# Product-key experts: one-hot products in three 16-bit parts of the weight, codes read from PSUM

## The chip, the cores and the metric

One core of a Trainium2 chip runs the whole program, a chain of nine layers. The metric is the device time of one execution in microseconds, the median of several runs. The profile is one execution taken by the hardware profiler; all its times are from that execution's start.

## What is computed

The change lies in the last layer, a product-key mixture of experts on 32 images of 113 tokens and 256 features. In short:

```
q = (rmsnorm(x) @ w_q.T) -> 8 heads x 2 halves
s1, i1 = top_k(q_first  . keys_first,  8)         # of 64 keys
s2, i2 = top_k(q_second . keys_second, 8)
fs, pk = top_k(s1[:, None] + s2[None, :], 8)      # of the 64 pairs
fi     = (i1 * 64 + i2)[pk]                       # expert 0..4095
hidden = gelu(xn . expert_down[fi]) * relu(fs)
out    = sum over heads and k of hidden * expert_up[fi]
```

The kernel gathers no expert rows. It computes the hidden value of all 4096 experts for every token, builds for every token the weight of every expert (zero for most), multiplies the two, and multiplies the result by all of `expert_up`.

## The kernel before

The layer is `peer` (line 2803). Its 16 steps (`steps`, line 2967) each take a pair of images, 226 columns. Instructions of each engine are written out by hand in queue order; semaphores join the engines.

A step's work, in TensorE's order:
- `hidden(k, i)`, 16 of them (line 2983): 8 load-and-multiply pairs of 32-bit operands each, 226 columns wide, into PSUM banks 1 to 3; ScalarE's `gelu` (line 3080) takes them out.
- after the second of them `codes_turned` (line 2961): three transposes bring the codes of the chosen experts, `codes` of 113 tokens x 3 x 128 chosen pairs, to 128 partitions in bank 7. Code 0 is the row 0 to 127 of the expert, code 1 its column, code 2 the weight `relu(fs)`. ScalarE's `turned_codes` (line 3065) copies them to `codesT` in SBUF.
- from the fourth hidden product on, `weights(k, ch)` (line 2994) after each, 15 chunks of 8 tokens (the last of 1). For each token one product of two one-hot matrices: `hot_rows` (128 chosen pairs x 128 rows) is the stationary operand, `hot_cols` (128 x 64, with the weight in place of the one) is moved. It gives the weight of all 4096 experts for that token in both images. ScalarE's `evacuate` (line 3073) takes it to `weight`.
- then the mean and variance of the layer norm for a later step, `similarities` for the next step, and 128 pairs of the up projection (line 3057), beside which VectorE's `best_experts` (line 2884) finds the next step's codes.

The one-hot matrices are made in a ring of 3 buffers (`HB`). VectorE's `one_hot(k, ch)` (line 3125) waits for the turned codes at chunk 0 and for the product three chunks back, then compares `ramp` with code 0 (line 3132, 1024 elements a partition) and with code 1 (line 3135, 512 elements). GpSimd waits for the second compare and multiplies it in place by code 2 (line 3119). TensorE waits for both.

In step 0 the hidden products all come before the chunks.

Of the kernel before, what the change touches and what calls it, by code (L numbers as in the profile page):

```python
# [16 lines left out]
P = 128  # L17
# [2785 lines left out]
def peer(nc, h, c, wq, keys_t, down_t, up, norm_w, out):  # L2803
# [9 lines left out]
    with Stage(nc, "peer_out") as so, Stage(nc, "peer") as st:  # L2813
# [11 lines left out]
        xn = st.sbuf("xn", [P, DK, PT])  # L2825
        names = ("sq2", "ms_mm", "log2_done", "rms_done", "xn_done", "sim_mm", "top_done", "idx_done", "pair_done", "best_done", "at_done",
                 "split_done", "hit_done", "mul_done", "sel_done", "u_done", "bits_done", "code_done", "t_done", "ct_done",
                 "hid_mm", "gelu_done", "rows_done", "hot_done", "cols_done", "g_mm", "evac_done", "wgt_done", "up_mm", "res_done")
        s = {x: st.sem(x) for x in names}

        def pair_cols(g):
# [41 lines left out]
        i2u, odd = (st.sbuf(x, [N, PB * CH], U32) for x in ("i2u", "odd"))  # L2873
        half_ = st.sbuf("half", [N, PB * CH], U32)
        codes = st.sbuf("codes", [N, 3, PB * CH])
        codesT = st.sbuf("codesT", [P, 3, N])
        HB = 3
        hot_rows = st.sbuf("hot_rows", [P, HB, CHUNK, P])
        hot_cols = st.sbuf("hot_cols", [P, HB, CHUNK, PB * EB])
        J = 2  # L2880
        HU = EB // J
        NC = len(CHUNKS)
# [84 lines left out]
        def steps(backs, fronts, afters):  # L2967

            with nc.Block(no_gpsimd_drain=True) as block:
# [11 lines left out]
                @block.tensor  # L2981
                def _(pe):
                    def hidden(k, i):
                        if i >= 3:
                            pe.wait_ge(s["gelu_done"], k * HU + i - 2)
                        elif k:
                            pe.wait_ge(s["idx_done"], (k + 1) * PB * SETS)
                        for jj in range(J):
                            for m in range(DK):
                                mm = nc.tensor.matmul(ps[1 + i % 3][:, jj * PT:(jj + 1) * PT], down[:, m, i * J + jj, :],  # L2990
                                                      xn[:, m, :], start=(m == 0), stop=(m == DK - 1))
                        mm.then_inc(s["hid_mm"], 1)

                    def weights(k, ch):
                        at = k * NC + ch
                        pe.wait_ge(s["rows_done"], at + 1)
                        pe.wait_ge(s["cols_done"], at + 1)
                        if ch >= HB:
                            pe.wait_ge(s["evac_done"], at - HB + 1)
                        elif k == 0 or ch == 0:  # L3000
                            pe.wait_ge(s["idx_done"], (k + 1) * PB * SETS)
                        else:
                            pe.wait_ge(s["res_done"], (k - 1) * DK + ch)
                        for t in range(CHUNKS[ch][1]):
                            mm = nc.tensor.matmul(ps[4 + ch % HB][:, t * PB * EB:(t + 1) * PB * EB], hot_rows[:, at % HB, t, :],  # L3005
                                                  hot_cols[:, at % HB, t, :], start=True, stop=True)
                        mm.then_inc(s["g_mm"], 1)

                    def keyed(m):

                        for half in range(2):
                            for j in range(SETS // 2):
                                i = half * SETS // 2 + j
                                mm = nc.tensor.matmul(ps[1 + 2 * m + half][:, j * KEYS:(j + 1) * KEYS],  # L3014
                                                      w_q[:, i, m * P:(m + 1) * P], keys[:, i, :], start=True, stop=True)
                            mm.then_inc(kq_mm, 1)

                    norm.tensor_mean(nc, pe, c["ones"], lambda m: h[:, m, pair_cols(0)])
                    norm.tensor_var(nc, pe, c["ones"], 1)
                    second_moment(pe, 0)  # L3020
                    pe.wait_ge(s["log2_done"], 1)
                    norm.tensor_mean(nc, pe, c["ones"], lambda m: h[:, m, pair_cols(1)])
                    pe.wait_ge(loaded, 48)
                    keyed(0)
                    norm.tensor_var(nc, pe, c["ones"], 2)
                    keyed(1)
                    second_moment(pe, 1)
                    similarities(pe, 0)
                    pe.wait_ge(big_in, 32)
                    for i in range(HU - KEPT):  # L3030
                        hidden(0, i)
                    codes_turned(pe, 0)
                    for i in range(HU - KEPT, HU):
                        hidden(0, i)
                    for k in range(len(backs)):
                        for i in range(HU if k else 0):
                            hidden(k, i)
                            if i == 1:
                                codes_turned(pe, k)
                            if 0 <= i - LAG < NC:  # L3040
                                weights(k, i - LAG)
                        for ch in range(HU - LAG if k else 0, NC):
                            weights(k, ch)
                        if afters[k] is not None:
                            pe.wait_ge(s["log2_done"], k + 2)
                            norm.tensor_mean(nc, pe, c["ones"], lambda m: h[:, m, afters[k]])
                        pe.wait_ge(s["gelu_done"], (k + 1) * HU)
                        pe.wait_ge(s["evac_done"], (k + 1) * NC)
                        if fronts[k] is not None:
                            similarities(pe, k + 1)  # L3050
                        if afters[k] is not None:
                            norm.tensor_var(nc, pe, c["ones"], k + 3)
                        for m in range(DK):
                            for j in range(EB):
                                if m == 0 and j % J == 0:
                                    pe.wait_ge(s["wgt_done"], k * HU + j // J + 1)
                                mm = nc.tensor.matmul(ps[5 + m][:, 0:PT], w_up[:, j, m * P:(m + 1) * P], hid[:, j, :],  # L3057
                                                      start=(j == 0), stop=(j == EB - 1))
                            mm.then_inc(s["up_mm"], 1)
                            if afters[k] is not None and m == 0:  # L3060
                                second_moment(pe, k + 2)

                @block.scalar
                def _(act):
                    def turned_codes(k):
                        act.wait_ge(s["t_done"], k + 1)
                        if k:
                            act.wait_ge(s["rows_done"], k * NC)
                            act.wait_ge(s["cols_done"], k * NC)
                        nc.scalar.activation(codesT[:, :, :].rearrange("p a n -> p (a n)"), ps[7][:, 0:3 * N], ACT.Copy)\  # L3070
                            .then_inc(s["ct_done"], 1)

                    def evacuate(k, ch):
                        t0, n = CHUNKS[ch]
# [35 lines left out]
                @block.gpsimd  # L3110
                def _(pool):
                    nc.gpsimd.iota(ramp[:, :], pattern=[[1, P]], base=0, channel_multiplier=0,
                                   allow_small_or_imprecise_dtypes=True).then_inc(set_, 1)
                    nc.gpsimd.memset(eps6[:, :], 1e-6).then_inc(set_, 1)
                    for k in range(len(backs)):
                        for ch, (t0, n) in enumerate(CHUNKS):
                            at = k * NC + ch
                            pool.wait_ge(s["hot_done"], at + 1)
                            nc.gpsimd.tensor_tensor(hot_cols[:, at % HB, 0:n, :], hot_cols[:, at % HB, 0:n, :],  # L3119
                                                    codesT[:, 2, t0:t0 + n].unsqueeze(2).to_broadcast([P, n, PB * EB]), ALU.mult)\  # L3120
                                .then_inc(s["cols_done"], 1)

                @block.vector
                def _(dve):
                    def one_hot(k, ch):
                        t0, n = CHUNKS[ch]
                        at = k * NC + ch
                        if ch == 0:
                            dve.wait_ge(s["ct_done"], k + 1)
                        if at >= HB:  # L3130
                            dve.wait_ge(s["g_mm"], at - HB + 1)
                        nc.vector.tensor_tensor(hot_rows[:, at % HB, 0:n, :], ramp[:, :].unsqueeze(1).to_broadcast([P, n, P]),  # L3132
                                                codesT[:, 0, t0:t0 + n].unsqueeze(2).to_broadcast([P, n, P]), ALU.is_equal)\
                            .then_inc(s["rows_done"], 1)
                        nc.vector.tensor_tensor(hot_cols[:, at % HB, 0:n, :], ramp[:, 0:PB * EB].unsqueeze(1).to_broadcast([P, n, PB * EB]),  # L3135
                                                codesT[:, 1, t0:t0 + n].unsqueeze(2).to_broadcast([P, n, PB * EB]), ALU.is_equal)\
                            .then_inc(s["hot_done"], 1)

                    norm.vector_centre(nc, dve, h[:, :, pair_cols(0)], 1)
                    norm.vector_scale(nc, dve, 1)  # L3140
# [173 lines left out]
```

## Time and profile before

| | |
|---|---|
| median of 3 runs | 5416.93 us (5414.80 to 5419.12) |
| profiled execution | 5420.56 us, span 5418.8 us |
| mean granted TensorE clock | 0.933 of 2.4 GHz |
| the layer's steps | about 4049 to 5419 us, 4910.08 to 4995.65 us is a settled step |

The page gives the busy time of each engine and the costliest groups of instructions. PE is TensorE's multiply, PEld its weight load, DVE VectorE, ACT ScalarE, POOL GpSimd. A row of the timeline merges neighbouring instructions of one line; in square brackets stands how long the engine was idle before it and what ended that.

### The profile page before, as it was taken

What the parts mean: (1) busy time and instruction counts of PE and PEld (TensorE: products, weight loads), DVE (VectorE), ACT (ScalarE), POOL (GpSimd) and SP (SyncE); (2) the same over time, 40 slices, a digit from 0 to 9 for tenths busy, and PEclk for the clock granted to TensorE, in tenths of its full rate; (3) what the DMA queues carried; (4) which work ended last, traced back from release to release, by engine and by line L of the source; (5) the groups of instructions that cost most, each with busy time, mean ns of one, the idle gap of its engine ahead of it and who ended that gap; (6) DMA issues with size and microseconds to landing.
All of it is one profiled execution on the core that took longest, in us unless ns stands there. A gap on an engine that the chain in (4) does not pass through costs nothing. (4 is left out here: it accounts for less than half of the span.)

```text
span 5418.8 us, 60637 instructions
## 1 busy us (share of the span) xinstructions
PE 4772.4 (88%) x20536; PEld 3161.5 (58%) x20536; DVE 3604.7 (67%) x7115; ACT 2141.6 (40%) x3993; POOL 2361.0 (44%) x1446
## 2 busy tenths in 40 slices
PE   7888899588888888888869998969989999999999
PEld 4555477333333333333325467934469999999998
DVE  4664222498889888998874232148856877778776
ACT  3664111255555555555532232346632222232221
POOL 3441400599999989999970000002212212122221
PEclk8998999699999989899988998979988999999999
DMA  1003233322222222222220005710020000000000
GB/s 69 1 1 108 74 118 106 99 73 69 70 69 69 69 63 69 69 69 70 69 61 0 6 1 206 280 37 1 1 82 3 4 3 4 4 3 4 3 4 4
DMA packets 153092, 286.93 MB, mean 53 GB/s; under 512 B 24441, under 2 KB 135024, under 8 KB 144206
## 3 DMA queue, kind: packets, MB, share of 16 engines
q1 hardware_dynamic: 144926, 263.59, 15.2%
q0 software_dynamic: 6656, 14.04, 0.8%
q10 hardware_dynamic: 1200, 5.42, 0.3%
q8 instruction: 164, 2.69, 0.2%
q14 instruction: 146, 1.20, 0.1%
HBM read 252.33 MB, written 33.42 MB: 53 GB/s over the span
## 5 line engine op out<-in xcount | busy, mean ns | idle before, releaser
L1507 PE MATMUL ssm_ps<-ssm_hc,net_ident 128*128 128x452 f32 x2048 | 961.0, 596 | 191.8 <-DVE ssm_hc L1764 109.9
L1686 POOL TENSOR_TENSOR ssm_dBu<-ssm_du,ssm_bc 128x904 f32<-128x904 f32 x512 | 1065.9, 2106 | 15.6 <-DMA ssm_bc<-ssm_rows 13.3
L1605 ACT ACTIVATE ssm_ps<-ssm_step,ssm_decay 128x448 f32<-128x448 f32 x1024 | 647.2, 636 | 661.6 <-DVE ssm_ps L1754 430.9
L1507 PEld LDWEIGHTS ssm_ps<-ssm_hc,net_ident 128*128 128x128 f32 x2048 | 391.8, 204 | 727.3 <-issue 343.7
L3119 POOL TENSOR_TENSOR peer_hot_cols<-peer_hot_cols,peer_codesT 128x512 f32<-128x512 f32 (+1 forms) x240 | 296.5, 1235 | 1093.1 <-DVE peer_hot_cols L3135 1093.1
L1754 DVE TENSOR_TENSOR_SCAN ssm_ps<-ssm_ps,ssm_dBu 128x452 f32<-128x452 f32 x512 | 565.2, 1104 | 130.3 <-ACT ssm_ps L1605 44.9
L1754 DVE TENSOR_TENSOR_SCAN ssm_hs<-ssm_ps,ssm_dBu 128x452 f32<-128x452 f32 x512 | 551.5, 1077 | 57.5 <-ACT ssm_ps L1605 34.3
L1695 POOL TENSOR_TENSOR ssm_hc<-ssm_hs,ssm_bc 128x904 f32<-128x904 f32 x256 | 539.0, 2106 | 75.5 <-DVE ssm_hs L1754 75.2
L3005 PEld LDWEIGHTS peer_ps<-peer_hot_cols,peer_hot_rows 128*128 128x128 f32 x3616 | 453.1, 199 | 30.7 <-DVE peer_hot_rows L3132 28.0
L3005 PE MATMUL peer_ps<-peer_hot_cols,peer_hot_rows 128*128 128x64 f32 x3616 | 446.4, 280 | 24.4 <-DVE peer_hot_rows L3132 23.2
L3132 DVE TENSOR_TENSOR peer_hot_rows<-peer_ramp,peer_codesT 128x1024 f32<-128x1024 f32 (+1 forms) x240 | 287.0, 1196 | 229.3 <-PE peer_ps L3005 216.3
L2990 PE MATMUL peer_ps<-peer_xn,peer_down 128*128 128x226 f32 x2048 | 437.8, 359 | 0.0
L3057 PE MATMUL peer_ps<-peer_hid,peer_up 128*128 128x226 f32 x2048 | 398.1, 354 | 1.5 <-DVE peer_hid L3165 1.5
L3057 PEld LDWEIGHTS peer_ps<-peer_hid,peer_up 128*128 128x128 f32 x2048 | 388.7, 190 | 6.4 <-issue 2.1
L2990 PEld LDWEIGHTS peer_ps<-peer_xn,peer_down 128*128 128x128 f32 x2048 | 374.3, 190 | 3.5 <-issue 0.5
L3082 ACT ACTIVATE peer_hid<-peer_ps 128x452 f32<-128x452 f32 x256 | 140.1, 547 | 434.0 <-PE peer_ps L2990 434.0
L1764 DVE TENSOR_TENSOR ssm_hc<-ssm_ps,ssm_bc 128x452 f32<-128x452 f32 x512 | 308.7, 603 | 0.0
L3076 ACT ACTIVATE peer_weight<-peer_ps 128x512 f32<-128x512 f32 (+1 forms) x240 | 144.3, 609 | 312.9 <-PE peer_ps L3005 312.9
L2609 POOL TENSOR_TENSOR rw_act<-rw_act 128x452 f32<-128x452 f32 x64 | 78.7, 1240 | 338.2 <-ACT rw_act L2487 338.2
L1557 PE MATMUL ssm_ps<-ssm_ln_out,ssm_w_in 128*128 128x452 f32 x256 | 138.5, 672 | 89.4 <-DVE ssm_conv L1773 89.0
L3135 DVE TENSOR_TENSOR peer_hot_cols<-peer_ramp,peer_codesT 128x512 f32<-128x512 f32 (+1 forms) x240 | 210.0, 875 | 0.0
L497 POOL TENSOR_TENSOR at_ex<-at_ex,at_rs 113x452 f32<-113x452 f32 x128 | 120.2, 939 | 200.7 <-DVE at_rs L566 195.2
(419 smaller groups left out, 7735.4 us busy)
## 6 DMA issues: line engine op xcount, KB each, us to landing
ssm_bc<-ssm_rows SPq DMA_DIRECT2D x256, 452.0 KB, 3.6
ex_w<-in_l_ffn_w SPq DMA_DIRECT2D x64, 1024.0 KB, 6.7
moe_w_gu<-in_moe_gate_up SPq DMA_DIRECT2D x16, 704.0 KB
slots_in<-rt_zeros SPq DMA_DIRECT2D x17, 640.0 KB, 8.6
moe_rows_in<-slots_in SPq DMA_DIRECT2D x16, 512.0 KB
slots_out<-xp_rows_out SPq DMA_DIRECT2D x16, 512.0 KB
moe_w_dn<-in_moe_down SPq DMA_DIRECT2D x16, 384.0 KB
peer_down<-in_peer_down_t SPq DMA_DIRECT2D x1, 4096.0 KB, 17.6
```

Of the source, the lines that this page charges most:

```text
L1507: nc.tensor.matmul(Y_BANK[j][:, 0:GT], c["ident"][:, :], hc[:, q % 2, j, :], start=False, stop=(n == S - 1))\
L1605: nc.scalar.activation(rows(dA(i % 2))[:, :, lo:lo + N - 1], rows(step[hf.d][:, j, :])[:, :, lo:lo + N - 1], ACT.Exp, scale=decay[hf.d][:, ...
L1686: nc.gpsimd.tensor_tensor(dBu[:, q % 2, j:j + 2, :], du[hf.d][:, j:j + 2, :], bc[:, q % RING, 0:1, :].to_broadcast([P, 2, GT]), ALU.mult). ...
L1695: nc.gpsimd.tensor_tensor(hc[:, q % 2, 0:2, :], hs[:, q % 2, :, :], bc[:, q % RING, 1:2, :].to_broadcast([P, 2, GT]), ALU.mult).then_inc(s ...
L1754: nc.vector.tensor_tensor_scan(flow(state, hf.d), flow(dA(i % 2), hf.d), flow(dBu[:, q % 2, j, :], hf.d), 0.0, ALU.mult, ALU.add).then_inc ...
L1764: nc.vector.tensor_tensor(hc[:, q % 2, j, :], HS_BANK[:, 0:GT], bc[:, q % RING, 1, :], ALU.mult)\
L2990: mm = nc.tensor.matmul(ps[1 + i % 3][:, jj * PT:(jj + 1) * PT], down[:, m, i * J + jj, :], xn[:, m, :], start=(m == 0), stop=(m == DK - 1))
L3005: mm = nc.tensor.matmul(ps[4 + ch % HB][:, t * PB * EB:(t + 1) * PB * EB], hot_rows[:, at % HB, t, :], hot_cols[:, at % HB, t, :], start=T ...
L3057: mm = nc.tensor.matmul(ps[5 + m][:, 0:PT], w_up[:, j, m * P:(m + 1) * P], hid[:, j, :], start=(j == 0), stop=(j == EB - 1))
L3119: nc.gpsimd.tensor_tensor(hot_cols[:, at % HB, 0:n, :], hot_cols[:, at % HB, 0:n, :], codesT[:, 2, t0:t0 + n].unsqueeze(2).to_broadcast([P ...
L3132: nc.vector.tensor_tensor(hot_rows[:, at % HB, 0:n, :], ramp[:, :].unsqueeze(1).to_broadcast([P, n, P]), codesT[:, 0, t0:t0 + n].unsqueeze ...
L3135: nc.vector.tensor_tensor(hot_cols[:, at % HB, 0:n, :], ramp[:, 0:PB * EB].unsqueeze(1).to_broadcast([P, n, PB * EB]), codesT[:, 1, t0:t0 ...
```

## The change

The weight is split into a sum of three 16-bit parts: `parts[:, 0]` is its rounding to 16 bits, `parts[:, 1]` the rounding of what is left, `parts[:, 2]` the rest. A one-hot matrix of 16 bits is exact, so the product with the full weight is the sum of three 16-bit products in PSUM. VectorE makes the first part's matrix itself (`lead_done`), GpSimd the other two in one instruction of twice the size. The row and column codes stay in bank 7, where VectorE reads them; the first part, widened again, is written there too (`LEAD`) by ScalarE. GpSimd cannot read PSUM, so ScalarE also brings the weight to SBUF (`value`).

```diff
-        codesT = st.sbuf("codesT", [P, 3, N])
+        value = st.sbuf("value", [P, N])
+        rest = st.sbuf("rest", [P, N])
+        parts = st.sbuf("parts", [P, 3, N], BF16)
+        codesT, LEAD = ps[7][:, 0:2 * N].rearrange("p (a n) -> p a n", n=N), ps[7][:, 3 * N:4 * N]
         HB = 3
-        hot_rows = st.sbuf("hot_rows", [P, HB, CHUNK, P])
-        hot_cols = st.sbuf("hot_cols", [P, HB, CHUNK, PB * EB])
+        hot_rows = st.sbuf("hot_rows", [P, HB, CHUNK, P], BF16)
+        hot_cols = st.sbuf("hot_cols", [P, HB, CHUNK, PB * EB], BF16)
+        hot_parts = st.sbuf("hot_parts", [P, HB, 3, CHUNK, PB * EB], BF16)
...
                         pe.wait_ge(s["rows_done"], at + 1)
+                        pe.wait_ge(s["lead_done"], at + 1)
                         pe.wait_ge(s["cols_done"], at + 1)
...
                         for t in range(CHUNKS[ch][1]):
-                            mm = nc.tensor.matmul(ps[4 + ch % HB][:, t * PB * EB:(t + 1) * PB * EB], hot_rows[:, at % HB, t, :],
-                                                  hot_cols[:, at % HB, t, :], start=True, stop=True)
+                            for i in range(3):
+                                mm = nc.tensor.matmul(ps[4 + ch % HB][:, t * PB * EB:(t + 1) * PB * EB], hot_rows[:, at % HB, t, :],
+                                                      hot_parts[:, at % HB, i, t, :], start=(i == 0), stop=(i == 2))
...
                     def turned_codes(k):
                         act.wait_ge(s["t_done"], k + 1)
                         if k:
-                            act.wait_ge(s["rows_done"], k * NC)
+                            act.wait_ge(s["lead_done"], k * NC)
                             act.wait_ge(s["cols_done"], k * NC)
-                        nc.scalar.activation(codesT[:, :, :].rearrange("p a n -> p (a n)"), ps[7][:, 0:3 * N], ACT.Copy)\
-                            .then_inc(s["ct_done"], 1)
+                        nc.scalar.activation(parts[:, 0, :], ps[7][:, 2 * N:3 * N], ACT.Copy).then_inc(s["ct_done"], 1)
+                        nc.scalar.activation(value[:, :], ps[7][:, 2 * N:3 * N], ACT.Copy).then_inc(s["ct_done"], 1)
+                        act.wait_ge(s["ct_done"], 3 * k + 1)
+                        nc.scalar.activation(LEAD, parts[:, 0, :], ACT.Copy).then_inc(s["ct_done"], 1)
...
                     for k in range(len(backs)):
+                        pool.wait_ge(s["ct_done"], 3 * k + 2)
+                        if k:
+                            pool.wait_ge(s["cols_done"], k * NC)
+                        nc.gpsimd.tensor_tensor(rest[:, :], value[:, :], parts[:, 0, :], ALU.subtract).then_inc(s["rest_done"], 1)
+                        pool.wait_ge(s["rest_done"], k + 1)
+                        nc.gpsimd.tensor_copy(parts[:, 1, :], rest[:, :]).then_inc(s["part_done"], 1)
+                        pool.wait_ge(s["part_done"], 2 * k + 1)
+                        nc.gpsimd.tensor_tensor(parts[:, 2, :], rest[:, :], parts[:, 1, :], ALU.subtract).then_inc(s["part_done"], 1)
+                        pool.wait_ge(s["part_done"], 2 * k + 2)
                         for ch, (t0, n) in enumerate(CHUNKS):
                             at = k * NC + ch
                             pool.wait_ge(s["hot_done"], at + 1)
-                            nc.gpsimd.tensor_tensor(hot_cols[:, at % HB, 0:n, :], hot_cols[:, at % HB, 0:n, :],
-                                                    codesT[:, 2, t0:t0 + n].unsqueeze(2).to_broadcast([P, n, PB * EB]), ALU.mult)\
+                            if at >= HB:
+                                pool.wait_ge(s["g_mm"], at - HB + 1)
+                            nc.gpsimd.tensor_tensor(hot_parts[:, at % HB, 1:3, 0:n, :],
+                                                    hot_cols[:, at % HB, 0:n, :].unsqueeze(1).to_broadcast([P, 2, n, PB * EB]),
+                                                    parts[:, 1:3, t0:t0 + n].unsqueeze(3).to_broadcast([P, 2, n, PB * EB]), ALU.mult)\
                                 .then_inc(s["cols_done"], 1)
...
                         if ch == 0:
-                            dve.wait_ge(s["ct_done"], k + 1)
+                            dve.wait_ge(s["ct_done"], 3 * k + 3)
                         if at >= HB:
                             dve.wait_ge(s["g_mm"], at - HB + 1)
+                            dve.wait_ge(s["cols_done"], at - HB + 1)
...
+                        dve.wait_ge(s["hot_done"], at + 1)
+                        nc.vector.tensor_tensor(hot_parts[:, at % HB, 0, 0:n, :], hot_cols[:, at % HB, 0:n, :],
+                                                LEAD[:, t0:t0 + n].unsqueeze(2).to_broadcast([P, n, PB * EB]), ALU.mult)\
+                            .then_inc(s["lead_done"], 1)
```

## Rows read from the trace of the kernel before

**Rows 1.** The page's busy line: busy us, share of the span, instructions.

```profile
PE 4772.4 (88%) x20536; PEld 3161.5 (58%) x20536; DVE 3604.7 (67%) x7115; ACT 2141.6 (40%) x3993; POOL 2361.0 (44%) x1446
```

**Rows 2.** Stretch, us; busy PE, PEld, DVE, ACT, POOL; clock; DMA: layer, one step.

```profile
4102.00:5378.00 1276.00, 1252.10 (x7621) 1175.25 (x7620) 991.66 (x3188) 343.37 (x586) 276.44 (x223) 1.00 0.01 4
...
4910.08:4915.32 5.24, 3.71 (x21) 3.29 (x19) 4.45 (x6) 1.99 (x4) 1.96 (x1) 1.00 0.13 44
4915.32:4958.99 43.67, 43.64 (x323) 43.49 (x323) 26.52 (x29) 14.84 (x26) 16.62 (x14) 1.00 0.00 1
4958.99:4995.65 36.66, 36.66 (x173) 32.14 (x173) 35.42 (x180) 6.70 (x11) 0.00 (x0) 1.00 0.00 1
```

**Rows 3.** Timeline of a settled chunk: start, us, engine, line.

```profile
4930.37 1.45 PEld L2990 LDWEIGHTS peer_ps<-peer_xn,peer_down 128*128 128x128 f32 x8
...
4930.63 1.22 DVE L3132 TENSOR_TENSOR peer_hot_rows<-peer_ramp,peer_codesT 128x1024 f32<-128x1024 f32 x1 [1.45 <-PE peer_ps L3005]
4931.77 0.68 DVE L3135 TENSOR_TENSOR peer_hot_cols<-peer_ramp,peer_codesT 128x512 f32<-128x512 f32 x1
4931.82 1.94 PEld L3005 LDWEIGHTS peer_ps<-peer_hot_cols,peer_hot_rows 128*128 128x128 f32 x16
...
4932.53 1.04 POOL L3119 TENSOR_TENSOR peer_hot_cols<-peer_hot_cols,peer_codesT 128x512 f32<-128x512 f32 x1 [2.23 <-DVE peer_hot_cols L3135]
4933.69 1.45 PEld L2990 LDWEIGHTS peer_ps<-peer_xn,peer_down 128*128 128x128 f32 x8
```

**Rows 4.** Multiplies and weight loads in long runs (timeline); loads by line (mean ns).

```profile
471.68 1.67 PE L911 MATMUL moe_ps<-rt_w_r,rt_normed 128*113 128x16 f32 x16
...
658.40 0.20 PEld L1236 LDWEIGHTS moe_ps<-net_ident,moe_rows_in 53*128 53x128 f32 x2 [0.17 <-issue]
...
3318.46 3.74 PE L2172 MATMUL ex_ps<-ex_xs,ex_w 128*128 128x113 f32 x32
3322.04 3.74 PE L2185 MATMUL ex_ps<-ex_hid,ex_w 128*128 128x113 f32 x32
...
4967.34 12.24 PEld L3057 LDWEIGHTS peer_ps<-peer_hid,peer_up 128*128 128x128 f32 x64
...
L3005 PEld LDWEIGHTS peer_ps<-peer_hot_cols,peer_hot_rows 128*128 128x128 f32 x3616 | 453.1, 199 | 30.7 <-DVE peer_hot_rows L3132 28.0 <-issue 1.7
...
L2964 PEld LDWEIGHTS peer_ps<-net_ident,peer_codes 113*128 113x128 f32 x48 | 5.9, 140 | 3.0 <-DVE peer_codes L2942 2.2
```

**Rows 5.** VectorE and GpSimd products: grouped (mean ns), then by line (ns min/median/max).

```profile
L3165 DVE TENSOR_TENSOR peer_hid<-peer_hid,peer_weight 128x452 f32<-128x452 f32 x256 | 139.5, 625 | 9.2 <-ACT peer_weight L3076 9.2
...
L3119 POOL TENSOR_TENSOR peer_hot_cols<-peer_hot_cols,peer_codesT 128x64 f32<-128x64 f32 x16 | 4.8, 302 | 14.1 <-DVE peer_hot_cols L3135 14.1
...
L1764 DVE TENSOR_TENSOR ssm_hc<-ssm_ps,ssm_bc x512: 600/602/629, 1078.9 to 2805.2; 128x452 f32<-128x452 f32 x171
...
L1686 POOL TENSOR_TENSOR ssm_dBu<-ssm_du,ssm_bc x512: 2080/2103/2158, 1072.7 to 2799.1; 128x904 f32<-128x904 f32 x171
```

**Rows 6.** Timeline of the start of a step.

```profile
4910.91 0.45 ACT L3070 ACTIVATE peer_codesT<-peer_ps 128x339 f32<-128x339 f32 x1
4911.39 1.23 DVE L3132 TENSOR_TENSOR peer_hot_rows<-peer_ramp,peer_codesT 128x1024 f32<-128x1024 f32 x1 [0.79 <-ACT peer_codesT L3070]
...
4913.30 1.96 POOL L3119 TENSOR_TENSOR peer_hot_cols<-peer_hot_cols,peer_codesT 128x512 f32<-128x512 f32 x1 [44.23 <-DVE peer_hot_cols L3135]
...
4914.27 1.53 DVE L3135 TENSOR_TENSOR peer_hot_cols<-peer_ramp,peer_codesT 128x512 f32<-128x512 f32 x1
4915.32 1.86 PEld L3005 LDWEIGHTS peer_ps<-peer_hot_cols,peer_hot_rows 128*128 128x128 f32 x16 [1.88 <-DVE peer_hot_rows L3132]
```

**Rows 7.** ScalarE's activations grouped by line and shape: busy us, mean ns.

```profile
L1605 ACT ACTIVATE ssm_ps<-ssm_step,ssm_decay 128x448 f32<-128x448 f32 x1024 | 647.2, 636 | 661.6 <-DVE ssm_ps L1754 430.9 <-DVE ssm_hs L1754 193.1 <-DVE ssm_ps L1826 21.9
L3082 ACT ACTIVATE peer_hid<-peer_ps 128x452 f32<-128x452 f32 x256 | 140.1, 547 | 434.0 <-PE peer_ps L2990 434.0
```

**Rows 8.** Busy time in the chunks of step 0, columns as in the second group.

```profile
4053.69:4100.33 46.64, 45.40 (x228) 45.18 (x227) 26.21 (x29) 8.96 (x15) 16.76 (x14) 0.55 0.00 1
```

More of the change, by code:

```diff
@@ L2827, in peer @@
                  "split_done", "hit_done", "mul_done", "sel_done", "u_done", "bits_done", "code_done", "t_done", "ct_done",
-                 "hid_mm", "gelu_done", "rows_done", "hot_done", "cols_done", "g_mm", "evac_done", "wgt_done", "up_mm", "res_done")
+                 "hid_mm", "gelu_done", "rows_done", "hot_done", "lead_done", "rest_done", "part_done", "cols_done", "g_mm", "evac_done", "wgt_done", "up_mm", "res_done")
         s = {x: st.sem(x) for x in names}
```

## Prediction

> **What bounds the kernel now.** I read the page's busy line first: TensorE is busy 88% of the span, VectorE 67%, GpSimd 44% [rows 1]. An average over nine layers says little of one, so I cut the last layer, the product-key experts, by stage. From 4102 to 5378 us TensorE is busy 1252 of 1276 us at the full granted clock, level 2.4 GHz [rows 2]. One of the 16 steps takes 85.57 us, the sum of three stretches: 5.24 us from the transposes of the codes to the first one-hot product, 43.67 us of one-hot products interleaved with hidden products, 36.66 us for the rest [rows 2]. In the second TensorE is busy 43.64 us and the weight-load row 43.49: it is dense, and only the array's work counts there. In the first it is idle for 1.53 us. The timeline says for whom: 1.88 us on the weight-load row, put down to VectorE's tile, but GpSimd's product of chunk 0 (4913.30 + 1.96) is what ends just before the load at 4915.32 [rows 6].
>
> The timeline of a settled chunk shows the rhythm [rows 3]: every 3.315 us (4930.37 to 4933.69) 8 loads of the hidden product and 16 of the one-hot product. VectorE's two compares take 1.14 us from start to start and 0.68 us, and before them it idles 1.45 us; GpSimd's product takes 1.04 us and idles 2.23.
>
> **What sets the price of a one-hot product.** 113 products a step appear as 226 load-and-multiply pairs: two for each 32-bit product. In long runs a pair with 128 weight columns comes every 112 ns (32 pairs from 3318.46 to 3322.04) when 113 columns are moved past it, and one with 113 weight columns in at most 1.67/16 = 104 ns with only 16 moved [rows 4]. So the pair costs its weight load and the multiply hides below it. With 226 columns moved the multiply decides: 12.24/64 = 191 ns [rows 4]. Check, for 64 columns: 8 x 191 + 16 x 112 = 3.32 us, the chunk above. A step has 226 x 0.112 = 25.3 us of one-hot pairs.
>
> **The change, part by part.**
>
> *Three 16-bit pairs for two 32-bit ones.* 339 pairs a step in place of 226. No 16-bit load is in this trace, so I bound it. Upper end: it costs what the 32-bit load costs, 112 ns. Nearest row: transposes are single-pass (48 instructions for 16 x 3), and their load of 128 32-bit columns takes 140 ns instead of 199; two in a row, with only 53 columns moved, finish in 0.20 us, so they are some 0.20 - 0.14 = 60 ns apart [rows 4]. A 32-bit product in two instructions whose load is twice that of one pass fits this: one pass is 112/2 = 56 ns. Lower end: the multiply itself, 64 columns in one pass; 191 ns for 226 columns in two passes gives 191 x 64/452 = 27 ns. I take 56 ns. Then 339 x 0.056 = 19.0 us, a gain of 6.3 us a step.
>
> The Trainium skill, TensorE: Matmul & The Clock Gate, section LDWEIGHTS (loading the stationary operand), gives a load as columns divided by 1.2, 107 ns for 128 columns whatever the type. The trace agrees for 32-bit loads (112 ns a pair); taken for 16 bits too, it speaks against this change, and the result is the rival "no cheaper load" below. The same page, section Weight-path perf modes, says that loads of 128 columns of a type other than 32-bit float get a fast path, measured at about twice the speed: by that, an estimate of 107/2 = 53 ns, the sum is the one I take.
>
> *VectorE.* It gains a third operation a chunk, the lead product, 512 elements. Its compares now read the codes from PSUM. A product of 452 columns takes 602 ns with a PSUM operand and 625 from SBUF alone [rows 5]: PSUM costs nothing that these rows show, and I add 0.03 us an operation. So 1.17 us to the second compare, 0.72 until that has ended (the new wait on its own result lets nothing overlap) with 0.04 for the semaphore, 0.63 for the lead product: 2.56 us a chunk against 1.82. It had 1.45 us idle in 3.315. The new chunk on TensorE is 8 x 0.191 + 24 x 0.056 = 2.87 us, so VectorE is hidden with 0.3 us to spare; behind its new waits (own result, GpSimd's product three chunks back) only its next compares are queued, and TensorE wants those later.
>
> *GpSimd.* Its product grows from 512 to 1024 elements. 64 elements take 0.30 us, 512 take 1.04: 1.65 ns an element, so 1.04 + 0.84 = 1.88 us [rows 3, 5]. The dearer row is 904 elements of full operands at 2.10 us, 2.4 us for 1024 [rows 5]. I take 2.1. That is below 2.87 if it isn't blocked. Today it is at the start of each step: while VectorE reads two SBUF operands the 1.04 us product takes 1.96 and the compare that overlaps it 1.53 instead of 0.68 [rows 3, 6]. With the codes in PSUM each VectorE operation in the loop reads one SBUF operand. For such operations the selective-scan layer has the row: 512 GpSimd products between 2080 and 2158 ns, beside VectorE products with one PSUM operand that stay between 600 and 629 [rows 5]. So the blocking goes.
>
> *The start of a step.* ScalarE turns the codes in three activations instead of one of 0.45 us [rows 6]: two of 113 columns out of PSUM, some 0.25 us each (452 columns take 547 ns and 339 take 0.45 us, so 0.9 ns a column [rows 6, 7]), and one from SBUF to PSUM, 0.09 us dearer by 636 against 547 ns [rows 7]; about 0.85 us with the wait, so VectorE starts 0.4 us later. Behind the wait of the third is a gelu that TensorE needs one hidden product later, covered. From there 1.17 + 0.72 + 2.1 + two semaphores of 0.06 = 4.1 us to TensorE's first one-hot product, against 4911.39 to 4915.32 = 3.93 today [rows 6]: there the gain of the lifted blocking is spent by the longer product. GpSimd's three small operations on the codes (113 columns, 0.4 us each by the 302 ns of 64 columns [rows 5]) end before the second compare does: hidden. Its new wait for the one-hot product three chunks back ends long before its turn; only its own product is queued behind it. TensorE's new wait for the lead product ends before that for GpSimd's. Sum: 0.5 us more idle a step; bounds 0 (ScalarE's operations overlap) and 1.0 (2.4 us product, slow small operations).
>
> *Nothing else moves.* Later parts of a step start from TensorE's products and keep their distances; no DMA is touched.
>
> **Sum.** A step gains 6.3 - 0.5 = 5.8 us; 15 steps 87 us. Step 0 ran at a mean granted clock of 0.55, mostly the 1.2 GHz level, 46.64 us for 226 pairs [rows 8], 206 ns each; 339 at 103 ns would be 35 us, but 15 chunks of VectorE at 2.56 hold it at 38: 8.5 us. Together 95.5 us. The profiled execution took 5420.6 us, 0.07% above the median 5416.9: 5420.6 - 95.5 = 5325, on the median's footing 5322. Forecast: 5322 us. With the load 3 ns to either side of the 56 and 60 ns above, 53 to 63, and the start between 0 and 1.0 us, a step gains 7.3 to 2.9 us: 5298 to 5370.
>
> **Rivals.**
>
> *Faster: the load falls below about 45 ns.* Then TensorE's chunk is under 1.53 + 24 x 0.045 = 2.6 us and VectorE sets the pace. Phase: 13 chunks of 2.6 plus about 1 us, 34.8 instead of 43.6 us; minus 0.5: 8.3 us a step, 133 us: 5284; at 2.5 us a chunk 5265. For it: the multiply alone needs 27 ns. Against it: no load of 128 columns here is closer than about 60 ns to its neighbour. Chance 0.2.
>
> *Slower: a 16-bit load is no cheaper.* 339 x 0.112 = 38.0 us, 12.7 more a step, plus 0.5; step 0 23 us: 15 x 13.2 + 23 = 221 us: 5638. It decides from (25.3 - 0.5)/339 = 73 ns on. For it: every non-transpose load of 128 columns here is 32-bit and costs this. Against: the transposes' loads. Chance 0.08.
>
> *Slower: GpSimd becomes the bound.* No 16-bit GpSimd product is in the trace. From about 3.3 us a chunk (3.2 ns an element) the change loses; at 4 ns, 13 x 4.1 + 2 - 43.6 = 11.7 us a step: 5604. Against: 1.65 to 2.33 ns in all its 32-bit rows, and unblocked ones. Chance 0.08.
>
> *The change doesn't pay though it works:* load between 68 and 75 ns, within 11 us of before. Chance 0.04.
>
> **How the numbers follow.** Forecast case 0.60, faster 0.20, no change 0.04, slower 0.16. 0.2%, 11 us, is about what a measurement of this kernel can tell from no change. The range takes the forecast's bounds and the faster rival whole, and a little of the ground between 63 and 68 ns: 5265 to 5380.
>
> **What the changed profile would show.** Right: 339 one-hot loads a step, 56 to 60 ns apart; chunk about 2.87 us with TensorE dense and VectorE idle about 0.3 us in it; GpSimd's product 1.9 to 2.4 us, never stretched; compares never 1.53; first product 0.5 us later after the transposes. Faster rival: idle TensorE before every chunk, released by VectorE or GpSimd. No cheaper load: loads 112 ns apart, chunk 4.2 us, TensorE dense. GpSimd rival: product over 2.9 us and TensorE waiting for it each chunk. A half clock in the loop would undo the sum as well.

## The result, and the profile after

The changed kernel takes 5243.2 us (median, 5241.1 to 5248.1) beside 5418.4 for the kernel before: a ratio of 0.9678, 95% interval 0.9668 to 0.9689, 175 us less. The forecast was 5322, the range 5265 to 5380: the sign was right, the gain nearly twice as large and 22 us beyond the range. The profiled execution took 5246.7 us, 173.8 less than that of before.

The page's busy line and the first lines of its chain of waits, answering to [rows 1]:

```profile
PE 4559.0 (87%) x22344; PEld 2900.3 (55%) x22344; DVE 3692.8 (70%) x7355; ACT 2144.3 (41%) x4025; POOL 2515.6 (48%) x1494
...
PE 12%; POOL 8%; issue 3%; DVE 1%; ACT 0%; POOLq 0%; ACTq 0%; DVEq 0%
POOL peer_hot_parts L3138 8%; PE peer_ps L3063 8%; PE peer_ps L2961 2%; PE peer_ps L2994 1%; DVE peer_hot_rows L3153 0%; PE peer_ps L107 0%; PE peer_ps L3011 0%; PE peer_ps L113 0%; PE peer_ps L2837 0%; PE peer_ps L3020 0%; DVE peer_idx L2899 0%; ACT peer_parts L3076 0%; POOLq L3137 0%; DVE peer_top L2895 0%; DVE peer_at L2912 0%
```

The stretches of a settled step, cut as in [rows 2] (busy PE, PEld, DVE, ACT, POOL; clock; DMA), and the chunks of step 0, as in [rows 8]:

```profile
4500.04:4505.56 5.52, 3.71 (x21) 3.29 (x20) 4.45 (x7) 2.12 (x6) 2.96 (x4) 1.00 0.12 42
4505.56:4538.22 32.66, 31.04 (x436) 27.32 (x436) 31.84 (x43) 14.81 (x25) 25.22 (x14) 1.00 0.01 2
4538.22:4575.00 36.78, 36.78 (x176) 32.15 (x173) 35.54 (x180) 6.75 (x11) 0.00 (x0) 1.00 0.00 1
...
4054.34:4087.59 33.25, 18.98 (x340) 17.38 (x340) 31.84 (x43) 8.66 (x14) 25.21 (x14) 0.57 0.01 1
```

A step is 74.96 us, 10.6 less than before: 11.0 from the chunks, 0.3 given back at the start and 0.1 in the rest. Step 0's chunks give 13.4. 15 x 10.6 + 13.4 = 172 us, all but 2 us of the difference.

A settled chunk in the timeline, answering to [rows 3]:

```profile
4518.46 1.45 PEld L2994 LDWEIGHTS peer_ps<-peer_xn,peer_down 128*128 128x128 f32 x8
...
4518.64 1.22 DVE L3153 TENSOR_TENSOR peer_hot_rows<-peer_ramp,peer_ps 128x1024 bf16<-128x1024 f32 x1
...
4519.77 0.68 DVE L3156 TENSOR_TENSOR peer_hot_cols<-peer_ramp,peer_ps 128x512 bf16<-128x512 f32 x1
4520.21 0.77 PEld L3011 LDWEIGHTS peer_ps<-peer_hot_parts,peer_hot_rows 128*128 128x128 bf16 x24 [0.29 <-DVE peer_hot_rows L3153]
...
4520.49 0.69 DVE L3160 TENSOR_TENSOR peer_hot_parts<-peer_hot_cols,peer_ps 128x512 bf16<-128x512 bf16 x1
4520.53 1.90 POOL L3138 TENSOR_TENSOR peer_hot_parts<-peer_hot_cols,peer_parts 128x1024 bf16<-128x1024 bf16 x1 [0.55 <-DVE peer_hot_cols L3156]
4520.90 1.45 PEld L2994 LDWEIGHTS peer_ps<-peer_xn,peer_down 128*128 128x128 f32 x8
4520.93 1.78 PE L2994 MATMUL peer_ps<-peer_xn,peer_down 128*128 128x226 f32 x8
4521.09 1.21 DVE L3153 TENSOR_TENSOR peer_hot_rows<-peer_ramp,peer_ps 128x1024 bf16<-128x1024 f32 x1
```

24 one-hot loads fit into 0.69 us (4520.21 to 4520.90), 29 ns apart, and TensorE now waits 0.29 us in each chunk. VectorE shows no idle time: 4518.64 to 4521.09 is 2.45 us. GpSimd idles 0.55 us a chunk and waits for VectorE. The chain nevertheless names GpSimd with 8%: it follows the last link of a handover, and GpSimd's product is that link (the one begun at 4518.08 ends at 4519.98, behind VectorE's lead product and just before the loads at 4520.21, although their row names VectorE's tile).

```profile
4518.04 0.69 DVE L3160 TENSOR_TENSOR peer_hot_parts<-peer_hot_cols,peer_ps 128x512 bf16<-128x512 bf16 x1
4518.08 1.90 POOL L3138 TENSOR_TENSOR peer_hot_parts<-peer_hot_cols,peer_parts 128x1024 bf16<-128x1024 bf16 x1 [0.55 <-DVE peer_hot_cols L3156]
```

Five of the settled steps hold a stretch of 3.4 us at half clock among their chunks and take 74.95 us all the same. In the step from 4799.86 us it is this one:

```profile
4806.58:4810.00 3.42, 3.42 (x29) 2.98 (x28) 3.39 (x5) 0.91 (x2) 2.87 (x2) 0.50 0.00 0
```

Behind it TensorE catches up without waiting, at 2.31 us a chunk (its hidden loads start at 4810.03, 4812.35 and 4814.66), while VectorE keeps its 2.45.

The start of a step, answering to [rows 6]:

```profile
4800.69 0.26 ACT L3076 ACTIVATE peer_parts<-peer_ps 128x113 bf16<-128x113 f32 x1
...
4800.99 0.28 ACT L3079 ACTIVATE peer_ps<-peer_parts 128x113 f32<-128x113 bf16 x1
...
4801.30 1.22 DVE L3153 TENSOR_TENSOR peer_hot_rows<-peer_ramp,peer_ps 128x1024 bf16<-128x1024 f32 x1 [1.03 <-ACT peer_ps L3079]
...
4802.01 0.39 POOL L3131 TENSOR_TENSOR peer_parts<-peer_rest,peer_parts 128x113 bf16<-128x113 f32 x1
...
4803.26 1.90 POOL L3138 TENSOR_TENSOR peer_hot_parts<-peer_hot_cols,peer_parts 128x1024 bf16<-128x1024 bf16 x1 [0.86 <-POOL peer_parts L3131]
...
4805.38 0.77 PEld L3011 LDWEIGHTS peer_ps<-peer_hot_parts,peer_hot_rows 128*128 128x128 bf16 x24 [2.16 <-DVE peer_hot_rows L3153]
```

### The profile page after: what moved, and what is told of

Its sections match the earlier page's. It is cut to its first block and busy times, and to the rows that moved or that the text cites. A ratio compares the mean times of both kernels' runs of the same rounds, so it can differ in the third digit from the quotient of the medians.

```text
span 5245.0 us, 65288 instructions
## 1 busy us (share of the span) xinstructions
PE 4559.0 (87%) x22344; PEld 2900.3 (55%) x22344; DVE 3692.8 (70%) x7355; ACT 2144.3 (41%) x4025; POOL 2515.6 (48%) x1494
## 3 DMA queue, kind: packets, MB, share of 16 engines
q14 instruction: 151, 1.24, 0.1%
## 5 line engine op out<-in xcount | busy, mean ns | idle before, releaser
L3138 POOL TENSOR_TENSOR peer_hot_parts<-peer_hot_cols,peer_parts 128x1024 bf16<-128x1024 bf16 (+1 forms) x240 | 433.9, 1811 | 127.1 <-DVE peer_hot_cols L3156 114.2
L3153 DVE TENSOR_TENSOR peer_hot_rows<-peer_ramp,peer_ps 128x1024 bf16<-128x1024 f32 (+1 forms) x240 | 276.6, 1152 | 16.2 <-ACT peer_ps L3079 16.2
L3011 PE MATMUL peer_ps<-peer_hot_parts,peer_hot_rows 128*128 128x64 bf16 x5424 | 203.6, 196 | 65.5 <-POOL peer_hot_parts L3138 65.4
L3011 PEld LDWEIGHTS peer_ps<-peer_hot_parts,peer_hot_rows 128*128 128x128 bf16 x5424 | 186.6, 100 | 115.6 <-DVE peer_hot_rows L3153 80.2
```

Of the source, the lines that this page charges most:

```text
L3138: nc.gpsimd.tensor_tensor(hot_parts[:, at % HB, 1:3, 0:n, :], hot_cols[:, at % HB, 0:n, :].unsqueeze(1).to_broadcast([P, 2, n, PB * EB]), ...
```

## The experiments

Theory: a 16-bit pair costs 29 ns, about what I had estimated for its 64-column multiply (27 ns), so VectorE's three operations set the pace. The rivals: GpSimd sets it; or the codes in PSUM carry the gain.

**What does a pair cost?** First 127 instead of 128 loaded columns, for two of the three parts:

```diff
                             for i in range(3):
-                                mm = nc.tensor.matmul(ps[4 + ch % HB][:, t * PB * EB:(t + 1) * PB * EB], hot_rows[:, at % HB, t, :],
+                                r = P - 1 if i else P
+                                mm = nc.tensor.matmul(ps[4 + ch % HB][0:r, t * PB * EB:(t + 1) * PB * EB], hot_rows[:, at % HB, t, 0:r],
```

> The changed kernel with 127 instead of 128 columns loaded for the second and third part (row 127 of the experts keeps only the first part). 16 of a chunk's 24 pairs are touched. Theory (a cheap load is a matter of 16 bits and full 128 columns): these pairs go up. At the 56 ns of my forecast TensorE's chunk is 1.45 + 0.29 + 16 x 0.056 = 2.64 us, 0.19 over VectorE's 2.45: about 5285. At the 112 ns of the 32-bit pair it is 3.53 us: about 5470. Rival (any 16-bit load is cheap): pairs stay 29 ns apart, 5243.

Measured 5303.3 us, ratio 0.9789 (0.9772 to 0.9805). Two rows of its timeline, the hidden loads of two chunks, and the one-hot loads with 127 columns grouped (busy us, mean ns); the last row is that of all one-hot loads, with 128 columns, in the changed kernel:

```profile
4855.82 1.45 PEld L2994 LDWEIGHTS peer_ps<-peer_xn,peer_down 128*128 128x128 f32 x8
...
4858.62 1.45 PEld L2994 LDWEIGHTS peer_ps<-peer_xn,peer_down 128*128 128x128 f32 x8
...
L3012 PEld LDWEIGHTS peer_ps<-peer_hot_parts,peer_hot_rows 128*127 128x127 bf16 x3616 | 289.6, 144 | 17.2 <-issue 0.4
...
L3011 PEld LDWEIGHTS peer_ps<-peer_hot_parts,peer_hot_rows 128*128 128x128 bf16 x5424 | 186.6, 100 | 115.6 <-DVE peer_hot_rows L3153 80.2 <-issue 29.7
```

The chunk is 2.80 us and TensorE dense. Without waiting its chunk is 2.31 us in the changed kernel (above, and below in the kernel that starts early), so 16 pairs became 0.49 us dearer: 29 + 0.49/16 = 60 ns. One column fewer doubles the price and takes the load's own row from 100 to 144 ns. So the cheap pair is a matter of the full 128 columns, and the dearer price is about my 56 ns (the time is 18 us above the 5285 that I had expected for it). Whether the 29 ns that are left are the multiply's or still the load's isn't shown: no run moves another number of columns.

Next, the three products of every token twice:

```diff
-                            for i in range(3):
+                            for i in (0, 1, 2, 0, 1, 2):
```

> The changed kernel with TensorE doing the three products of every token twice (the second three overwrite the first), 48 pairs a chunk. Theory (a pair costs its multiply, 29 to 36 ns): TensorE's chunk goes from 2.31 to 3.0 to 3.17 us and TensorE sets the pace, 8 to 10 us a step more: 5360 to 5400. If a pair cost 56 ns, as I forecast: 1.45 + 48 x 0.056 = 4.14 us a chunk, about 5600. Rival (GpSimd sets the pace and TensorE has room for all of it): 5243.

Measured 5339.2 us, ratio 0.9855 (0.9838 to 0.9871), less than I had expected. Its timeline:

```profile
4880.48 1.45 PEld L2994 LDWEIGHTS peer_ps<-peer_xn,peer_down 128*128 128x128 f32 x8
...
4881.93 1.63 PEld L3011 LDWEIGHTS peer_ps<-peer_hot_parts,peer_hot_rows 128*128 128x128 bf16 x48
...
4883.49 1.45 PEld L2994 LDWEIGHTS peer_ps<-peer_xn,peer_down 128*128 128x128 f32 x8
```

Chunk 3.01 us: 24 more pairs cost 3.01 - 2.31 = 0.70 us, 29 ns each. Of that 0.14 us went into the room that TensorE had below VectorE's 2.45; the other 0.56, in some 12 chunks, makes 6.5 us a step. The 36 ns of my upper end came from the busy time of 24 multiplies (0.86 us), which includes the tail of the last one.

Last, 127 columns for all three parts, which puts my forecast's price back:

```diff
-                                mm = nc.tensor.matmul(ps[4 + ch % HB][:, t * PB * EB:(t + 1) * PB * EB], hot_rows[:, at % HB, t, :],
+                                mm = nc.tensor.matmul(ps[4 + ch % HB][0:P - 1, t * PB * EB:(t + 1) * PB * EB], hot_rows[:, at % HB, t, 0:P - 1],
...
```

ScalarE then takes out 127 rows, and GpSimd clears `weight` once beforehand.

> The changed kernel with 127 of 128 columns loaded for all three parts, so that every one-hot pair costs the 58 ns that the pairs with 127 columns showed, about the price of my forecast (the weights of expert row 127 stay zero). Theory (the price of the pair is the step of the forecast that failed): TensorE's chunk is 2.80 us, as with two parts of 127 columns, plus 8 x 0.028 = 3.03 us, dense, 3.2 us a step over 5303: about 5353 us, near the forecast's 5322 and inside its range. Rival (other steps of the forecast failed as well and cancelled): outside 5300 to 5380.

Measured 5364.6 us, ratio 0.9904 (0.9887 to 0.9920), inside the forecast's range and 12 us over what I expected. Its settled chunks come every 3.00 us: (3.00 - 2.31)/24 = 29 ns more a pair, 58. Most steps take 81.3 or 82.9 us: the dearer ones, and two of 84.5, hold stretches of 3.4 us at half clock, some 18 us in all in the profiled execution (5358.6 us).

**Who sets the pace?** VectorE's lead product taken away (and the first part with it):

```diff
-                        pe.wait_ge(s["lead_done"], at + 1)
...
-                            for i in range(3):
+                            for i in (1, 2):
...
-                        dve.wait_ge(s["hot_done"], at + 1)
-                        nc.vector.tensor_tensor(hot_parts[:, at % HB, 0, 0:n, :], hot_cols[:, at % HB, 0:n, :],
...
```

> The changed kernel without VectorE's lead product (the first part is left out; GpSimd's two parts and TensorE's two products of them stay). Theory (VectorE sets the pace): VectorE's chunk falls to 1.13 + 0.68 = 1.82 us, and the next bounds are GpSimd's 1.90 and TensorE's 1.45 + 16 x 0.029 = 1.92: chunk 1.95 us, 7 us a step: about 5138. Rival (GpSimd sets the pace): GpSimd's work is as before, so 5235 to 5243.

Measured 5132.8 us, ratio 0.9471 (0.9456 to 0.9487): VectorE it was. (TensorE has 8 pairs a chunk less here as well; the next run, with 16 less, shows that this alone leaves the pace as it is.) In the timeline TensorE is dense at 2.08 us a chunk (I had summed 1.95; a step still falls by 6.7 us, and step 0, which I had left out, by 7.5), and GpSimd's 1.90 fits in:

```profile
4747.53 1.45 PEld L2994 LDWEIGHTS peer_ps<-peer_xn,peer_down 128*128 128x128 f32 x8
...
4749.61 1.07 PEld L2994 LDWEIGHTS peer_ps<-peer_xn,peer_down 128*128 128x128 f32 x6
...
4749.66 1.90 POOL L3137 TENSOR_TENSOR peer_hot_parts<-peer_hot_cols,peer_parts 128x1024 bf16<-128x1024 bf16 x1 [0.17 <-DVE peer_hot_cols L3155]
```

Then the converse, the lead part alone; GpSimd multiplies 8 elements:

```diff
-                            for i in range(3):
+                            for i in range(1):
...
-                            nc.gpsimd.tensor_tensor(hot_parts[:, at % HB, 1:3, 0:n, :],
+                            nc.gpsimd.tensor_tensor(hot_parts[:, at % HB, 1, 0:1, 0:8],
...
```

> The changed kernel with the lead part alone: the second and third part are left out (GpSimd multiplies 8 elements a chunk instead of 1024, TensorE does one product of three). Theory (VectorE's three operations set the pace): the chunk stays 2.45 us and only the lag of GpSimd's product behind VectorE goes, at the first product of a step and at the last, 1.4 us a step: about 5222 us. Rival (GpSimd sets the pace, as its share in the chain of waits suggests): the chunk falls towards TensorE's 1.7 us, 8 us a step: about 5120.

Measured 5244.0 us, ratio 0.9676 (0.9660 to 0.9692): no change, where I expected 21 us less. GpSimd doesn't set the pace: VectorE's chunk stays 2.45 us, and the chunks end 1.4 us earlier after the step's transposes (4833.08 - 4796.38 = 36.70 us, for 4837.97 - 4799.86 = 38.11). But what follows took that back:

```profile
4830.00:4834.20 4.20, 1.78 (x22) 1.51 (x20) 3.52 (x9) 2.07 (x5) 0.40 (x2) 1.00 0.00 0
4834.20:4837.70 3.50, 3.50 (x5) 1.25 (x4) 3.50 (x7) 1.27 (x2) 0.00 (x0) 0.51 0.02 7
4837.70:4841.20 3.50, 3.50 (x9) 1.42 (x8) 3.50 (x8) 0.00 (x0) 0.00 (x0) 1.00 0.00 0
```

TensorE was busy 1.78 of the 4.20 us before, then the granted clock is at 1.2 GHz for 3.4 us, and the similarities get through 5 multiplies in a stretch where the next one of equal length holds 9. To see whether that is all, TensorE does the lead product three times:

```diff
-                            for i in range(1):
+                            for i in (0, 0, 0):
```

> The kernel with the lead part alone, but with TensorE doing the lead product of every token three times (each overwrites the one before), as many products as the changed kernel; GpSimd's product and the other two parts stay left out. With the lead part alone the chunks ended 1.4 us earlier in a step, but after them the granted clock was at its lower level (1.2 GHz) for 3.4 us in most steps. Theory (only this clock took the 1.4 us back): with TensorE as busy as in the changed kernel the clock stays up behind the chunks, about 5222 us. Rival (something else behind the chunks takes it): 5244, as with the lead part alone.

Measured 5222.1 us, ratio 0.9638 (0.9622 to 0.9654). No stretch at half clock is left in the settled steps: the chunks take 32.7 us in both runs, and what follows 36.8 for 38.3. With the lead part alone, too, the step from 4871.40 us has no such stretch and takes 73.4 us, the ten before it 75.0. More work, 22 us less: the clock was the cause.

**What do the codes in PSUM give?** The kernel before with this part alone:

```diff
-        codesT = st.sbuf("codesT", [P, 3, N])
+        value = st.sbuf("value", [P, N])
+        codesT = ps[7][:, 0:2 * N].rearrange("p (a n) -> p a n", n=N)
...
-                        nc.scalar.activation(codesT[:, :, :].rearrange("p a n -> p (a n)"), ps[7][:, 0:3 * N], ACT.Copy)\
+                        nc.scalar.activation(value[:, :], ps[7][:, 2 * N:3 * N], ACT.Copy)\
```

> The kernel before with one part of the change: the row and column codes stay in PSUM, ScalarE brings only the weight to SBUF; products stay 32-bit, two passes. Theory (the price of the one-hot pair carries the gain): TensorE stays dense at 3.315 us a chunk, and only the start of a step gains, GpSimd's first product falls from 1.96 to about 1.04 us and ScalarE's copy from 0.45 to 0.26: 1.1 us a step, about 5400 us. Rival (the codes in PSUM carry the gain, since GpSimd is no longer held up): most of the 175 us, below 5300.

Measured 5378.9 us, ratio 0.9925 (0.9908 to 0.9941), 39 us less where I expected 18. A settled step is 84.47 us, 1.1 less, all of it at the start: 17 us, as expected. The other 22.7 are step 0's (89.5 to 66.8 us). Two windows there, of the kernel before and of this one:

```profile
4054.00:4060.00 6.00, 4.76 (x38) 4.55 (x36) 6.00 (x6) 1.69 (x3) 4.49 (x3) 0.89 0.00 0
4060.00:4070.00 10.00, 10.00 (x48) 10.00 (x49) 6.51 (x7) 1.85 (x3) 4.52 (x4) 0.50 0.01 2
```

```profile
4054.00:4060.00 6.00, 6.00 (x55) 6.00 (x53) 5.24 (x7) 1.96 (x4) 3.03 (x4) 1.00 0.01 3
4060.00:4070.00 10.00, 10.00 (x92) 10.00 (x92) 10.00 (x12) 3.67 (x6) 6.23 (x6) 1.00 0.00 0
```

Before, TensorE idles 1.24 us while GpSimd and VectorE hold each other up, and then runs at 1.2 GHz; here it doesn't idle and stays at 2.4. This run lifts both the hold-up and the low clock. While the clock of the kernel before was still up, its chunks came every 2.59 us (loads from 4053.69, 4056.28 and 4058.87 us); 14 such chunks and the last would be some 37 us, an estimate, for 46.6 at half clock and 25.3 here. By that some 10 of the 22.7 us are the clock's and the rest the hold-up's. In the changed kernel step 0 is at half clock as before [rows 8] (0.57 above), at no cost in the chunks, since TensorE is busy only 18.98 of 33.25 us there.

The changed kernel with the codes in SBUF:

```diff
-        codesT, LEAD = ps[7][:, 0:2 * N].rearrange("p (a n) -> p a n", n=N), ps[7][:, 3 * N:4 * N]
+        codesT, LEAD = st.sbuf("codesT", [P, 2, N]), parts[:, 0, :]
...
-                        nc.scalar.activation(LEAD, parts[:, 0, :], ACT.Copy).then_inc(s["ct_done"], 1)
+                        nc.scalar.activation(codesT[:, :, :].rearrange("p a n -> p (a n)"), ps[7][:, 0:2 * N], ACT.Copy)\
+                            .then_inc(s["ct_done"], 1)
```

> The changed kernel with its row and column codes copied to SBUF by ScalarE and the lead product fed from SBUF, so that VectorE's operations of the loop read two SBUF operands again. Theory: GpSimd and VectorE hold each other up as at the start of a step before; if they take turns a chunk costs up to 2.45 + 1.90 = 4.35 us instead of 2.45, 14 x 1.9 = 26 us a step: 5500 to 5650 us, slower than the kernel before. Rival (the hold-up is small or only at the start): 5240 to 5300.

Measured 5641.9 us, ratio 1.0412 (1.0395 to 1.0429). Its timeline:

```profile
5081.31 0.69 DVE L3160 TENSOR_TENSOR peer_hot_parts<-peer_hot_cols,peer_parts 128x512 bf16<-128x512 bf16 x1
5081.35 2.40 POOL L3138 TENSOR_TENSOR peer_hot_parts<-peer_hot_cols,peer_parts 128x1024 bf16<-128x1024 bf16 x1 [1.76 <-DVE peer_hot_cols L3156]
5081.92 2.92 DVE L3153 TENSOR_TENSOR peer_hot_rows<-peer_ramp,peer_codesT 128x1024 bf16<-128x1024 f32 x1
...
5086.09 2.92 DVE L3153 TENSOR_TENSOR peer_hot_rows<-peer_ramp,peer_codesT 128x1024 bf16<-128x1024 f32 x1
```

The chunk is 4.17 us. GpSimd's product is 0.5 us longer, about as much as it overlaps the lead product, and the row compare ends 1.1 us behind it: they take turns. The codes in PSUM alone are worth 39 us, but without them the change loses. The Trainium skill, SBUF — State Buffer, section Who interferes with whom, says that a VectorE instruction with two SBUF inputs contends with a GpSimd instruction that reads SBUF, and one with at most one, outside the two-port modes, doesn't; the trace agrees (2.92 against 1.21 us).

**Better versions.** VectorE's order becomes columns, rows, lead:

```diff
+                        nc.vector.tensor_tensor(hot_cols[:, at % HB, 0:n, :], ramp[:, 0:PB * EB].unsqueeze(1).to_broadcast([P, n, PB * EB]),
...
                         nc.vector.tensor_tensor(hot_rows[:, at % HB, 0:n, :], ramp[:, :].unsqueeze(1).to_broadcast([P, n, P]),
...
-                        nc.vector.tensor_tensor(hot_cols[:, at % HB, 0:n, :], ramp[:, 0:PB * EB].unsqueeze(1).to_broadcast([P, n, PB * EB]),
...
```

> The changed kernel with VectorE's operations of a chunk in the order columns, rows, lead. The lead product no longer waits for the operation right before it, so VectorE's chunk goes from 2.45 to about 2.33 us (the 0.72 us from the second compare to the lead becomes 0.60), and GpSimd gets its operand 1.1 us earlier in every chunk. Theory (VectorE sets the pace, GpSimd's product follows it at the start and the end of a step): 14 x 0.12 + 1.1 = 2.8 us a step, about 5200. Rival (GpSimd's product sets the pace of the settled chunks): only the start gains, 1.1 us a step, about 5227.

Measured 5199.2 us, ratio 0.9593 (0.9577 to 0.9609), as the theory had it. On top of it the weight code goes to bank 0 (`WEIGHT`), and the compares no longer wait for ScalarE:

```diff
-        codesT, LEAD = ps[7][:, 0:2 * N].rearrange("p (a n) -> p a n", n=N), ps[7][:, 3 * N:4 * N]
+        codesT, WEIGHT, LEAD = ps[7][:, 0:2 * N].rearrange("p (a n) -> p a n", n=N), ps[0][:, 2 * N:3 * N], ps[0][:, 3 * N:4 * N]
...
-            for i in range(3):
-                mm = nc.tensor.transpose(ps[7][:, i * N:(i + 1) * N], codes[:, i, :], c["ident"][0:N, 0:N])
-            mm.then_inc(s["t_done"], 1)
+            pe.wait_ge(s["log2_done"], min(k + 2, STEPS))
+            for i in (2, 1, 0):
+                mm = nc.tensor.transpose(WEIGHT if i == 2 else ps[7][:, i * N:(i + 1) * N], codes[:, i, :], c["ident"][0:N, 0:N])
+                if i != 1:
+                    mm.then_inc(s["t_done"], 1)
...
-                            dve.wait_ge(s["ct_done"], 3 * k + 3)
+                            dve.wait_ge(s["t_done"], 2 * k + 2)
...
+                        if ch == 0:
+                            dve.wait_ge(s["ct_done"], 3 * k + 3)
                         dve.wait_ge(s["hot_done"], at + 1)
...
```

> The kernel with columns first, and the weight code transposed into bank 0 instead of bank 7, ahead of the two other codes: VectorE's compares start right after the transposes, beside ScalarE's three operations, and only the lead product waits for these. TensorE waits for the logarithm that last read bank 0, which is done by then. VectorE starts about 0.7 us earlier in each step; since it sets the pace the whole phase moves: 0.6 to 0.8 us a step, about 5190. If GpSimd's three small operations hold its first product: nothing, about 5200.

Measured 5187.0 us, ratio 0.9569 (0.9553 to 0.9585): the best that leaves nothing out, 56 us under the changed kernel. Its timeline:

```profile
4789.09 1.45 PEld L2996 LDWEIGHTS peer_ps<-peer_xn,peer_down 128*128 128x128 f32 x8
...
4789.53 1.21 DVE L3158 TENSOR_TENSOR peer_hot_rows<-peer_ramp,peer_ps 128x1024 bf16<-128x1024 f32 x1
...
4790.55 0.93 PEld L3013 LDWEIGHTS peer_ps<-peer_hot_parts,peer_hot_rows 128*128 128x128 bf16 x24
...
4791.40 1.45 PEld L2996 LDWEIGHTS peer_ps<-peer_xn,peer_down 128*128 128x128 f32 x8
...
4791.86 1.21 DVE L3158 TENSOR_TENSOR peer_hot_rows<-peer_ramp,peer_ps 128x1024 bf16<-128x1024 f32 x1
```

VectorE needs 2.33 us a chunk, and TensorE, dense, 2.31. These are now as good as equal; by them a faster VectorE alone would bring almost nothing in the chunks, which no run tests.

## Why the prediction was wrong

*The pair at 56 ns: this step failed.* Measured 29 ns, near my lower bound of 27. I took 56 from the nearest row, the transposes' loads [rows 4], and halved 112, which agreed. Both are prices of an ordinary one-pass load: with 127 columns the 16-bit load takes 144 ns (the transposes' 140) and the pair 58 to 60 ns. The row was read rightly and was a row of the wrong kind: full 128 columns of 16 bits are loaded faster (100 ns for 144). The Trainium skill, TensorE: Matmul & The Clock Gate, section Weight-path perf modes, has just these conditions, and the trace agrees (29 against 58 to 60 ns); I had applied its factor of two to 107 ns, which the trace bears out for 32-bit loads (112 ns a pair), and not to the price of a one-pass load. How close such loads could follow each other by themselves isn't shown: 29 ns is also about what I estimated for the multiply. The same page's section LDWEIGHTS, columns divided by 1.2, gives 106 ns for 127 columns; the spacing of 58 to 60 ns does not agree.

*VectorE hidden with 0.3 us to spare: fell with it.* TensorE's chunk is 2.31 us and not 2.87, so VectorE sets the pace, and my "faster" rival came true. VectorE's chunk was 2.45 us for 2.56: 1.13 to the second compare, 0.72 to the lead product (as priced), 0.60 to the next compare, because that overlaps the end of the lead product. Even the rival's end of 5265 us (2.5 us a chunk) stopped short, since its phase was 0.85 us too long, the start 0.2 too dear and step 0 5 us too slow: 15 x 1.05 + 5 = 21 us.

*GpSimd at 2.1 us, unblocked: right.* 1.90 us, near the lower of my two figures (1.88), and never over 1.905; the codes in SBUF show the blocking that was avoided.

*The start of a step, 0.5 us more: mechanism right, size 0.28.* ScalarE's three activations overlap and take 0.58 us (4800.69 to 4801.27), not 0.85. GpSimd's small operations end at 4802.40, before the second compare, as said.

*Step 0, 8.5 us: 13.4 measured.* At half clock too, but VectorE's 2.45 us set it, and TensorE's pairs left room.

*Nothing else moves: nearly.* The rest of a step is 0.1 us longer.

With 58 ns a pair the kernel comes to 5365 us, inside the range and 43 above the forecast: the price explains that the range was missed. The longer chunk makes some 27 us (3.00 for 2.87 us, 14 chunks, 15 steps), mostly because what stands beside the 24 pairs takes 1.61 us and not the 1.53 of my sum; the stretches at half clock make some 18; the cheaper start and step 0 take a few back. That it lands inside the range is in part such offsets.

## What to carry to other kernels

A price taken from the nearest row holds only if the operation takes the same path; where two bounds lie on either side of another engine's pace (27 and 56 ns, with the turn near 45 by my sum), the range and the chances should hold both. When one engine's work shrinks, compute the next engine's chunk to 0.1 us, since it becomes the forecast. Put an independent operation between one and its consumer on the same engine, and early what feeds another engine: exchanging two compares was worth 44 us here.

## What the runs showed of the hardware

- One loaded column fewer, 127 for 128 at 16 bits: 29 becomes 58 to 60 ns a pair, and the load's row 144 ns for 100.
- The granted clock can take a gain back: with the lead part alone 1.4 us a step were lost to 3.4 us at 1.2 GHz behind the chunks, and redundant products brought 22 us. In step 0 of the kernel before it cost some 10 us, an estimate.
